# A routed block's gates: four broadcast DMAs, or one with the experts' rows interleaved

**Profile.** The page is one execution under the profiler, slowest core; times in us unless marked ns, Lnnn a source line. Parts: engine busy times, 40 slices in busy tenths (PEclk is TensorE's granted clock), DMA queues, the critical chain, the costliest instruction groups (busy, mean ns, idle before and its releaser), DMA issues.

```text
span 740.9 us, 10715 instructions
## 1 busy us (share of the span) xinstructions
PE 713.8 (96%) x3024; PEld 478.1 (65%) x3024; DVE 444.6 (60%) x1177; ACT 456.2 (62%) x833; POOL 267.2 (36%) x460
## 2 busy tenths in 40 slices
PE   6899999998999999989999999999999999999997
PEld 5556656765676667656766676567666756666663
DVE  3254576568476766674865766568666675664432
ACT  5556677657656765776577556855775577445542
POOL 4212152536251543263423543444425253422100
PEclk8999999999999999999999999999999999999999
DMA  7354433333233243423522333324232433343553
GB/s 292 89 143 118 129 90 116 83 91 92 80 106 108 64 107 79 115 81 82 129 79 87 87 100 102 101 79 110 71 93 82 105 99 94 111 109 102 134 142 100
DMA packets 53707, 77.47 MB, mean 105 GB/s; under 512 B 17808, under 2 KB 17936, under 8 KB 53264
## 3 DMA queue, kind: packets, MB, share of 16 engines
q1 hardware_dynamic: 53360, 76.49, 37.0%
q10 hardware_dynamic: 288, 0.29, 0.2%
HBM read 72.51 MB, written 4.19 MB: 104 GB/s over the span
## 4 chain that ended last, share of the span: by engine, by line
PE 74%; POOL 9%; DVE 5%; ACT 5%; SPq 3%; DMA 2%; issue 2%; DVEq 0%; POOLq 0%; ACTq 0%
PE acc_ps L390 29%; PE up_ps L376 8%; PE up_ps L377 8%; PE up_ps L378 8%; PE d_ps L512 4%; PE b_ps L358 3%; SPq L318 2%; POOL seg_hi L961 2%; POOL seg_lo L963 2%; PE acc_ps L394 2%; PE b_ps L409 2%; PE a_ps L503 2%; PE a_ps L494 1%; PE d_ps L508 1%; ACT L596 1%
## 5 line engine op out<-in xcount | busy, mean ns | idle before, releaser
L390 PE MATMUL acc_ps<-hidden,w 128*128 128x512 f32 x640 | 326.7, 596 | 1.5 <-DVE hidden L705 1.5
L705 DVE TENSOR_TENSOR hidden<-up_ps,gates 128x512 f32<-128x512 f32 x256 | 174.2, 687 | 202.0 <-ACT up_ps L544 154.3
L544 ACT ACTIVATE up_ps<-up_ps,small 128x512 f32<-128x512 f32 x256 | 166.7, 658 | 182.8 <-PE up_ps L378 182.1
L376 PE MATMUL up_ps<-xn_hi,w_hi 128*128 128x512 f32 x320 | 243.7, 761 | 4.2 <-DVE hidden L705 2.5
L390 PEld LDWEIGHTS acc_ps<-hidden,w 128*128 128x128 f32 x640 | 110.3, 190 | 26.0 <-issue 7.4
L377 PE MATMUL up_ps<-xn_lo,w_hi 128*128 128x512 f32 x320 | 126.8, 396 | 0.0
L378 PE MATMUL up_ps<-xn_hi,w_lo 128*128 128x512 f32 x320 | 126.4, 395 | 0.0
L376 PEld LDWEIGHTS up_ps<-xn_hi,w_hi 128*128 128x128 f32 x320 | 60.8, 190 | 82.9 <-issue 57.9
L377 PEld LDWEIGHTS up_ps<-xn_lo,w_hi 128*128 128x128 f32 x320 | 60.8, 190 | 69.1 <-issue 68.4
L378 PEld LDWEIGHTS up_ps<-xn_hi,w_lo 128*128 128x128 f32 x320 | 60.3, 188 | 14.4
L544 ACT ACTIVATE hidden<-up_ps,small 128x512 f32<-128x512 f32 x64 | 43.1, 687 | 26.8 <-PE up_ps L378 26.1
(11 more groups left out here) (184 smaller groups left out, 1087.7 us busy)
## 6 DMA issues: line engine op xcount, KB each, us to landing
gates<-gate_rows SPq DMA_DIRECT2D x1024, 64.0 KB, 2.0
gate_rows<-weights SPq DMA_DIRECT2D x64, 32.0 KB, 1.7
out_x<-x_res SPq DMA_DIRECT2D x8, 256.0 KB, 2.3
x_res<-in_x SPq DMA_DIRECT2D x1, 1536.0 KB, 14.0
w<-in_w SPq DMA_DIRECT2D x1, 1280.0 KB, 10.4
gate_chan<-in_w SPq DMA_DIRECT2D x1, 1024.0 KB, 7.8
x_res<-in_x SPq DMA_DIRECT2D x2, 256.0 KB, 7.2
seg<-in_win SPq DMA_DIRECT2D x1, 386.0 KB, 10.8
```

Of the source, the lines that this page charges most:

```text
L376: nc.tensor.matmul(o, wh, m.xn_hi[:, r % 2, :], start=True, stop=False)
L390: nc.tensor.matmul(m.acc_ps[:, :], m.w2[:, k * P:(k + 1) * P], m.hidden[:, n % RING, :], start=k == 0, stop=k == BLOCKS - 1).then_inc(s["d ...
L544: nc.scalar.activation(o if is_routed(n) else m.hidden[:, n % RING, :], o, ACT.Silu, bias=m.small[:, C_B1 + block_of(n):C_B1 + block_of(n) ...
L705: nc.vector.tensor_tensor(m.hidden[:, n % RING, :], m.up_ps[n % UP_BANKS][:, :], m.gates[:, g % GATE_RING, :], ALU.mult).then_inc(s["gated ...
```

**Starting point.**

| | before |
|---|---|
| time, median of 3 runs | 742.63 us (742.18 to 743.33) |
| profiled execution | 742.61 us, span 740.9 us |
| mean granted TensorE clock | 0.992 |
| TensorE busy (matmul) | 713.8 us, 96% |
| VectorE busy | 444.6 us, 60% |
| ScalarE busy | 456.2 us, 62% |
| GpSimd busy | 267.2 us, 36% |
| main DMA queue, share of 16 engines | 37.0% for 76.49 MB |
| gate broadcasts, `gates<-gate_rows` | 1024 issues of 64 KB, 2.0 us from issue to landing (median) |
| store of a batch, `out_x<-x_res` | 8 issues of 256 KB, 2.3 us from issue to landing (median) |
| SiLU of a routed block on ScalarE (L544) | 256 times, 658 ns |
| VectorE waits for gates (L705) | 38.2 us in 27 waits |
| SyncE waits at L318 for VectorE's gated product | 159.1 us in 97 waits |

**Task.**

```python
def ffn(x, router_w, router_b, w1, b1, w2, b2, sw1, sb1, sw2, sb2):
    # 64 experts of width 32, the 8 best of each token; 2 shared experts of width 256
    xf = x.reshape(-1, 128)
    probs = softmax(xf @ router_w + router_b)
    tw, ti = top_k(probs, 8)
    tw = tw / sum(tw)
    for e in range(64):
        h = silu(xf @ w1[e] + b1[e]) @ w2[e] + b2[e]
        cw = sum(where(ti == e, tw, 0.0), axis=-1)      # the token's gate for expert e
        acc = acc + cw[:, None] * h
    return acc + sum(silu(xf @ sw1[i] + sb1[i]) @ sw2[i] + sb2[i] for i in range(2))

x = x + 0.5 * ffn(layernorm(x), ...)
x = x + mixer(layernorm(x), ...)      # projection, causal convolution, scan over 512 steps, gate, RMS norm
x = x + 0.5 * ffn(layernorm(x), ...)
```

**Change tried.** The 128 rows of a routed block, until now expert by expert (32 rows of expert 0, then 32 of expert 1, and so on), are interleaved: row `4 i + q` is hidden unit `i` of expert `q`. The columns of `w1`, the rows of `w2` and the entries of `b1` are permuted on the host to match. The four gate rows then go down the partitions in turn, 32 times over, and one DMA writes all 128 partitions. VectorE waits for one completion instead of four. The bytes are the same.

```diff
@@ gate_in, SyncE
         sp.wait_ge(*done(s["gated"], g - GATE_RING))
-        for q in range(EPB):
-            sp.dma_start(m.gates[q * HE:(q + 1) * HE, g % GATE_RING, :],
-                         m.gate_rows[r % 2, q, j:j + 1, :].to_broadcast([HE, SEQ])
-                         ).then_inc(s[f"gate_in{g % GATE_RING}"], 16)
+        sp.dma_start(m.gates[:, g % GATE_RING, :],
+                     m.gate_rows[r % 2, :, j, :].unsqueeze(0).to_broadcast([HE, EPB, SEQ])
+                     ).then_inc(s[f"gate_in{g % GATE_RING}"], 16)
@@ gated, VectorE
-        dve.wait_ge(s[f"gate_in{g % GATE_RING}"], (g // GATE_RING + 1) * EPB * 16)
+        dve.wait_ge(s[f"gate_in{g % GATE_RING}"], (g // GATE_RING + 1) * 16)
@@ packed, on the host
-                         f["w1"].transpose(1, 0, 2).reshape(D, E * HE)], axis=1)
-    w2 = np.concatenate([f["sw2"].reshape(SHARED, P, D), f["w2"].reshape(ROUTED, P, D)], axis=0)
-    b1 = np.concatenate([f["sb1"].reshape(SHARED, P), f["b1"].reshape(ROUTED, P)], axis=0)
+                         f["w1"].reshape(ROUTED, EPB, D, HE).transpose(2, 0, 3, 1).reshape(D, E * HE)], axis=1)
+    w2 = np.concatenate([f["sw2"].reshape(SHARED, P, D), f["w2"].reshape(ROUTED, EPB, HE, D).transpose(0, 2, 1, 3).reshape(ROUTED, P, D)],
+                        axis=0)
+    b1 = np.concatenate([f["sb1"].reshape(SHARED, P), f["b1"].reshape(ROUTED, EPB, HE).transpose(0, 2, 1).reshape(ROUTED, P)],
+                        axis=0)
```

**Effect.** Change in run time: -0.68%.

The kernel takes 737.49 us after the change (median of 4 runs, 737.20 to 738.72) against 742.4 us before (median of 4 runs; the table of before has three of them). The ratio is 0.9932, with a 95% interval of 0.992 to 0.9944: 0.7% faster, inside the range of the prediction and 0.2 us from its number.

A forecast was written before the change was run, and what follows sets the result against it. TensorE, busy 96% of the span, was taken to bound the kernel. Tail 3.0, first run 2 and router's waits 0.3 us sum to 5.3 us saved, giving 737.3 us, range 734.0 to 740.5 us.

The forecast's parts named there:

- SyncE's issues bound the gates where no mixer runs, and only there: Gate issues on SyncE: four cost about 1.86 us a block, over 1.55 us without a mixer, under the 2.3 us average.
- A block's gates would be complete in 2.7 us and not 3.8 us: Gate landing after SyncE turns to a block: 0.42 + 2.3 us, the landing taken from the 256 KB store.
- The tail gives 3.0 us: End of the kernel: last down matmul starts at about 732 us, not 735.05 us, about 3.0 us earlier.
- The first run gives back 2 of the 2.5 us that TensorE waits for gated blocks: First run: TensorE waits 2.5 us for gated blocks, of which 2 us were expected back.
- A few tenths from the router's waits: Router's waits: a shorter delay of VectorE takes a few tenths off, counted as 0.3 us.
- A transfer that repeats four rows in turn might land in 6 us or more: Gate landing, strongest way to end slower: 6 us or more, not 2.3 us; kernel about 748 us; chance of slower 0.04.

**Why the prediction was right, and where its terms were off.**

The main cause of the 4.9 us is SyncE's time for issuing DMAs, in the stretches where no mixer lengthens the blocks. Before the change SyncE issued four gate DMAs a block, 0.42 us each and 0.46 us apart, 1.86 us a block. In the first run it issued 64 of them in 30.7 us, of which it waited only about 2 us, and VectorE waited 21.4 us for gates; in the last run, where TensorE needs 1.55 us a block, the last down matmul came 4.6 us after the last up matmul. With one issue of 0.51 us a block the sixteenth gated product of the first run starts at 51.7 us instead of 56.7 us, TensorE is 3.0 us ahead when the first run's products end, at about 56 us, and still 3.0 us ahead at 709 us, and the tail shrinks to 2.4 us. That is 3.0 + 2.2 = 5.2 of the 5.3 us between the two spans.

The runs show that it is SyncE's time. With the rows of the change kept and four issues a block back, each to every fourth partition and 0.59 us long, the kernel took 787.8 us. With the one large transfer kept and three small issues behind it, 2.55 us a block in all, it took 785.2 us. With two issues of half the size, 1.27 us a block and so under the 1.55 us, it took 737.3 us, as with one. And with one issue a block in the first run alone, and those four of 0.59 us elsewhere, TensorE reached the same matmul in the second run at 76.43 us, to the hundredth where the whole change has it, against 79.40 us before the change.

Point by point:

- *SyncE's issues bound the gates where no mixer runs, and only there.* Right. Between 56 and 709 us nothing was gained, though SyncE's wait for free buffers rose from 159.1 to 457.1 us over the kernel. An engine whose issues are the pace only in the first run and at the end shows no sign of it in an average over the span.
- *A block's gates would be complete in 2.7 us and not 3.8 us.* This step failed. The transfer of 256 KB lands 3.5 us after its issue (3.76 us for the first) and not 2.3 us, and the first four issues of before needed 3 x 0.46 + 2.1 = 3.5 us, as the landing counts from the start of the issue. The first gated product is 0.3 us later than before. The landing had been taken from a store of equal size in the other direction. It cost the forecast nothing, since with four buffers what counts is how fast gates follow each other, not how soon a set lands.
- *The tail gives 3.0 us.* Mis-sized: 2.2 us. The last down matmul was set right behind the last product, at about 732 us; but four down matmuls of 0.86 us stand behind the last up matmul, and the fourth cannot start sooner than 2.4 us after it.
- *The first run gives back 2 of the 2.5 us that TensorE waits for gated blocks.* This step failed too, though its size was near: the run gives 3.0 us, and by another way. 2.0 of the 2.5 us are one wait for the first product of the run, and the first gates do not come sooner. The up matmul behind that wait starts at 28.72 us before, 29.00 us after, and with two issues a block at 28.68 us, again after a wait of 2.0 us. (After the change that wait shows as 0.7 us, as half clock before it made TensorE come later.) The lead is gained behind it, where the gates follow each other faster: 1.4 us by 31 us, a half-clock stretch of before falling in that piece (weighed behind this list), 2.1 us by 42 us, 3.0 us by 53 us. The wait before one matmul had been read as the loss.
- *A few tenths from the router's waits.* TensorE's wait for the router's normalised rows fell from 8.5 to 8.1 us, and 0.3 us of that lie in its longest wait (3.9 and 3.6 us), before 46 us. TensorE is no further ahead at 709 us than at 56 us: nothing more of it reached the end.
- *A transfer that repeats four rows in turn might land in 6 us or more.* It did not with 32 as the outermost count. With the same single issue but the rows expert by expert, an outermost count of 4, the landing was 12.4 us, the kernel 822.4 us, and only 4 of 16 completions came for an issue. The risk was real and lay in the shape of the transfer; the Trainium skill, page "DMA: Bandwidth & Descriptors", section "Why a DMA increments its semaphore by 16 and not by 1", has the number of engines as the largest up to 16 that divides the slowest dimension of both sides, and by it a count of 32 spreads over all 16 engines, as the trace after the change shows with 16 small packets an issue.

The sum was near (5.3 us forecast, 4.9 us measured between medians, 5.3 us between spans) partly because the tail's 0.8 us too much and the first run's 1.0 us too little cancel. One thing is argued and not measured: that the first run's 3.0 us owe nothing to the half-clock stretch that the profile of before has at 28.7 to 32.2 us (granted clock 0.53) and that of after has at 20.5 to 24.0 us (0.52). After the change it cost nothing that lasted, as a run with two issues a block and a full clock in both windows was only 0.3 us ahead. Before the change it held TensorE back by 1.6 us at once. But the chain of waits there runs from 24.42 to 43.83 us through SyncE's issues, gates, products and the router, and not through TensorE, so TensorE would have had to wait for that product at any clock. No profile of that kernel with a full clock there was taken. Nor was the first run's or the tail's share measured with four issues of 0.42 us a block elsewhere.

**What to carry to other kernels.**

Count what the issuing engine spends on a block, issues times their spacing, and compare it with the shortest block of the kernel, not with the average one: here 1.86 us against 1.55 us cost 5 us of 742 us, 2.5 us cost 50, and 1.27 us cost no more than 0.5 us did. When several small DMAs are merged into one, arrange the data so that the outermost count of the transfer is a multiple of the number of DMA engines, 16 here; the same merge with 4 outermost was 85 us slower than with 32. Take the landing of the merged transfer from one in the same direction, counted from the start of the issue, and work the tail out from what must still run behind the last product.

**What the runs showed of the hardware that was not expected.**

- A DMA issue does not have one price in SyncE. A gate issue to 32 adjoining partitions took 421 ns (median), one to every fourth partition 594 ns, one of 128 partitions with the four rows in turn 513 ns, and one of 64 partitions 594 ns. The same issue of 128 partitions took 592 ns when small issues stood between, and the store of a batch 422 ns before the change and 591 ns after it. What sets this was not tried.
- With the bytes of a block equal, a gate DMA of 64, 128 and 256 KB landed in 2.0, 2.9 and 3.5 us. The store of 256 KB took 2.3 us before the change and 3.6 us after it; which transfers were ahead of it in the queue may be the reason, but no run shows it.
- The Trainium skill, page "DMA: Bandwidth & Descriptors", section "Issuing engines are not separate DMA queues", calls a sequencer's time to initiate a DMA usually small relative to the DMA itself. That held here for each one, 0.42 us against a landing 2.0 us after the issue, and yet these times in a row, not the transfers, were the pace of the first run.
